# A third pair of PSUM banks for the relation products of the second edge stage

## The edit

The three banks' worth of ps_c, ps_d and ps_e are dealt out anew. Products go round three pairs (ps_a, ps_b, ps_c) in the order of tiles, so that a product waits for the masks of the product three tiles before, where it waited for the one two tiles before. Sums move to ps_d. Turned rows and rows of keys share ps_e: the rows of keys of a batch wait for the copy of its turned rows, and the next turn waits for the comparisons of those keys. As the pair of a tile depends on 4 b + j modulo 3, the loops of TensorE, VectorE and ScalarE are written out for 12 batches where they were for 4. The cut diff:

```diff
+TURNS = 12
+        y_ps = [ps_a, ps_b, ps_c]
+        sum_ps = ps_d
+        turn_ps = ps_e
...
 # VectorE
+            def rel_mask(b, w, j):
+                u = w % 2
...
-                                        ps_a[:].rearrange("p (r o) -> p r o", r=R)[:, rels],
+                                        y_ps[(w + j) % 3][:].rearrange("p (r o) -> p r o", r=R)[:, rels],
...
-            for b in range(SETS):
+            for b in range(TURNS):
                 rel_body(b, b)
-            with dve.Fori(SETS, NB - 9, SETS) as b:
-                for q in range(SETS):
-                    rel_body(b + q, q)
-            for b in range(NB - 6, NB + 1):
-                rel_body(b, b % SETS)
+            with dve.Fori(TURNS, NB - 25, TURNS) as b:
+                for w in range(TURNS):
+                    rel_body(b + w, w)
+            for b in range(NB - 14, NB + 1):
+                rel_body(b, b % TURNS)
...
 # ScalarE
-                nc.scalar.copy(r_T[u][:], ps_d[:]).then_inc(rT_ready, 1)
+                nc.scalar.copy(r_T[u][:], turn_ps[:]).then_inc(rT_ready, 1)
...
-                nc.scalar.copy(r_sum[w][:].rearrange("p j d -> p (j d)"), ps_c[:, 0:512]).then_inc(sum2, 1)
+                nc.scalar.copy(r_sum[w][:].rearrange("p j d -> p (j d)"), sum_ps[:]).then_inc(sum2, 1)
...
 # TensorE
             def rel_turn(b, q):
                 pe.wait_ge(rows_normal, b + 1)
-                if is_past(b, 1):
-                    pe.wait_ge(rT_ready, b)
+                rows_read = b if is_past(b, 1) else 1
+                pe.wait_ge(same2, rows_read)
+                pe.wait_ge(across2, rows_read)
                 for j in range(J):
-                    last = nc.tensor.transpose(ps_d[:, P * j:P * (j + 1)], hg[:, J * q + j, :], ident[:])
+                    last = nc.tensor.transpose(turn_ps[:, P * j:P * (j + 1)], hg[:, J * q + j, :], ident[:])
...
             def rel_rows(b, u):
                 pe.wait_ge(parts2, b + 1)
                 if is_past(b, 1):
-                    pe.wait_ge(same2, b)
-                    pe.wait_ge(across2, b)
+                    pe.wait_ge(rT_ready, b + 1)
...
-            def rel_product(b, u, j):
+            def rel_product(b, w, j):
+                u = w % 2
                 if j == 0:
                     pe.wait_ge(rT_ready, b + 1)
-                if is_past(b, 1) or j >= 2:
-                    pe.wait_ge((masked_even, masked_odd)[j % 2], J // 2 * b + j // 2)
-                    if j % 2 == 0:
-                        pe.wait_ge(masked_even_b, J // 2 * b + j // 2)
-                y = (ps_a, ps_b)[j % 2]
+                if j == 3:
+                    pe.wait_ge(masked_even, 2 * b + 1)
+                    pe.wait_ge(masked_even_b, 2 * b + 1)
+                elif is_past(b, 1) and j == 1:
+                    pe.wait_ge(masked_even, 2 * b)
+                    pe.wait_ge(masked_even_b, 2 * b)
+                elif is_past(b, 1):
+                    pe.wait_ge(masked_odd, 2 * b - 1 + j // 2)
+                y = y_ps[(w + j) % 3]
```

More of the change, by code:

```diff
@@ L914, in rel_repeats @@
                 dve.wait_ge(rows2_psum, b + 1)
-                nc.vector.tensor_tensor(r_same[u][:], ps_e[:].rearrange("p (j e) -> p j e", j=J),
+                nc.vector.tensor_tensor(r_same[u][:], turn_ps[:].rearrange("p (j e) -> p j e", j=J),
                                         r_edge[u][:, 0:J].unsqueeze(2).to_broadcast([P, J, P]), ALU.is_equal
@@ L919, in rel_repeats @@
                 by_pair = r_edge[u][:, 0:J].rearrange("p (k i) -> p k i", i=2)
-                nc.vector.tensor_tensor(r_across[u][:], ps_e[:].rearrange("p (k i e) -> p k i e", i=2, e=P)[:, :, 0],
+                nc.vector.tensor_tensor(r_across[u][:], turn_ps[:].rearrange("p (k i e) -> p k i e", i=2, e=P)[:, :, 0],
                                         by_pair[:, :, 1].unsqueeze(2).to_broadcast([P, J // 2, P]), ALU.is_equal
@@ L946, in rel_scatter_rows @@
                 nc.vector.tensor_copy(r_idx[q][:], r_key[q % 2]).then_inc(sidx2, 1)
-            def rel_mask(b, u, j):
+            def rel_mask(b, w, j):
+                u = w % 2
                 dve.wait_ge(hot2, b + 1)
@@ L968, in rel_add_up, with rel_body @@
                                         AX.X, ALU.add).then_inc(selected, 1)
-            def rel_body(b, q):
-                u = q % 2
+            def rel_body(b, w):
+                q, u = w % SETS, w % 2
                 if exists(b):
-                    rel_mask(b, u, 0)
+                    rel_mask(b, w, 0)
                 if exists(b - 1):
@@ L981, in rel_body @@
                     rel_add_up(b, u, 0)
-                    rel_mask(b, u, 2)
+                    rel_mask(b, w, 2)
                 if exists(b + SETS):
@@ L1236, in rel_mask, with rel_body @@
                 for q in range(0 if j % 2 == 1 else R // 2, R):
-                    last = nc.scalar.activation(by_rel[:, q], (ps_a, ps_b)[j % 2][:, D * q:D * (q + 1)], ACT.Copy,
+                    last = nc.scalar.activation(by_rel[:, q], y_ps[(w + j) % 3][:, D * q:D * (q + 1)], ACT.Copy,
                                                 scale=hot[u][:, j, q:q + 1])
                 last.then_inc((masked_even_b, masked_odd)[j % 2], 1)
-            def rel_body(b, q):
-                u = q % 2
+            def rel_body(b, w):
+                q, u = w % SETS, w % 2
                 if exists(b):
-                    rel_mask(b, u, 0)
-                    rel_mask(b, u, 1)
+                    rel_mask(b, w, 0)
+                    rel_mask(b, w, 1)
                 if exists(b + 2):
@@ L1254, in rel_body @@
                 if exists(b):
-                    rel_mask(b, u, 3)
+                    rel_mask(b, w, 3)
                 if exists(b + 2):
@@ L1263, in _ @@
             rel_turned(0, 0)
-            for b in range(SETS):
+            for b in range(TURNS):
                 rel_body(b, b)
[L1266 to L1270, removed]
+            with act.Fori(TURNS, NB - 25, TURNS) as b:
+                for w in range(TURNS):
+                    rel_body(b + w, w)
+            for b in range(NB - 14, NB + 1):
+                rel_body(b, b % TURNS)
             def last_body(n, u):
@@ L1480, in rel_rows @@
                 if is_past(b, 1):
-                    pe.wait_ge(same2, b)
-                    pe.wait_ge(across2, b)
+                    pe.wait_ge(rT_ready, b + 1)
                 for j in range(J):
-                    last = key_rows(ps_e[:, P * j:P * (j + 1)], r_parts[u], j)
+                    last = key_rows(turn_ps[:, P * j:P * (j + 1)], r_parts[u], j)
                 last.then_inc(rows2_psum, 1)
-            def rel_product(b, u, j):
+            def rel_product(b, w, j):
+                u = w % 2
                 if j == 0:
                     pe.wait_ge(rT_ready, b + 1)
-                if is_past(b, 1) or j >= 2:
-                    pe.wait_ge((masked_even, masked_odd)[j % 2], J // 2 * b + j // 2)
-                    if j % 2 == 0:
-                        pe.wait_ge(masked_even_b, J // 2 * b + j // 2)
-                y = (ps_a, ps_b)[j % 2]
+                if j == 3:
[7 more added lines that the diff above has]
+                y = y_ps[(w + j) % 3]
                 for a in range(2):
@@ L1507, in rel_sums, with rel_body @@
                 for j in range(J):
-                    last = nc.tensor.matmul(ps_c[:, P * j:P * (j + 1)], r_same[u][:, j, :], r_sel[u][:, j, :],
+                    last = nc.tensor.matmul(sum_ps[:, P * j:P * (j + 1)], r_same[u][:, j, :], r_sel[u][:, j, :],
                                             start=True, stop=(j % 2 == 1))
                     if j % 2 == 0:
-                        nc.tensor.matmul(ps_c[:, P * j:P * (j + 1)], r_across[u][:, j // 2, :],
+                        nc.tensor.matmul(sum_ps[:, P * j:P * (j + 1)], r_across[u][:, j // 2, :],
                                          r_sel[u][:, j + 1, :], start=False, stop=True)
                 last.then_inc(sum2_psum, 1)
-            def rel_body(b, q):
-                u = q % 2
+            def rel_body(b, w):
+                q, u = w % SETS, w % 2
                 if exists(b):
-                    rel_product(b, u, 0)
-                    rel_product(b, u, 1)
-                    rel_product(b, u, 2)
+                    rel_product(b, w, 0)
+                    rel_product(b, w, 1)
+                    rel_product(b, w, 2)
                 if exists(b + 1):
@@ L1525, in rel_body @@
                 if exists(b):
-                    rel_product(b, u, 3)
+                    rel_product(b, w, 3)
                 if exists(b + 1):
@@ L1531, in _ @@
             rel_turn(0, 0)
-            for b in range(SETS):
+            for b in range(TURNS):
                 rel_body(b, b)
[L1534 to L1538, removed]
+            with pe.Fori(TURNS, NB - 25, TURNS) as b:
+                for w in range(TURNS):
+                    rel_body(b + w, w)
+            for b in range(NB - 14, NB + 1):
```

(1 more changed line is left out.)

## The program it belongs to

```python
h = relu(layernorm(x));  x = x + edge_attention(h, src, dst, type3)   # first edge stage
h = relu(layernorm(x))                                                # 50,000 nodes x 128
hr = einsum('nd,rdo->rno', h, weight)                                 # 8 relations
msg = hr[edge_type, src]                                              # 50,000 edges
agg = segment_sum(msg, dst, 50000)
x = x + relu(agg + h @ self_loop_weight + bias)
```

## The kernel as it stood

| | before |
|---|---|
| median of 3 runs | 3487.73 us (3484.83 to 3492.42) |
| profiled execution, its own time | 3490.35 us |
| its span in the profile | 3488.2 us |
| busy over the whole span | PE 81%, DVE 83%, ACT 77%, POOL 74% |
| second edge stage | from about 1980 to 3215 us of the span |

### One profiled run, no edit

How to read it: one execution, slowest core, us unless ns; L and a number is a source line. 1 busy time by engine, 2 the same in 40 slices (tenths; PEclk the granted TensorE clock), 3 DMA queues, 4 the chain that set the end, 5 groups by cost and what they waited for, 6 DMA issues and landing times. The chain is left out here.

```text
span 3488.2 us, 112174 instructions
## 1 busy us (share of the span) xinstructions
PE 2819.7 (81%) x41360; PEld 2035.1 (58%) x41360; DVE 2901.1 (83%) x7825; ACT 2684.3 (77%) x6427; POOL 2577.1 (74%) x2030
## 2 busy tenths in 40 slices
PE   3799989899898988888886677778787877785776
PEld 2577777777777777767774334434443444343665
DVE  6688888888888888878884688888888888886998
ACT  4688888888888888878884677777777777775776
POOL 7777777787777777777773687888888888886332
PEclk9899999999999999999997899999999999998888
DMA  8644444444444444444443333333333333333787
GB/s 264 182 87 87 82 85 85 85 86 83 85 85 85 86 87 85 80 80 84 85 78 53 77 40 40 41 41 41 41 41 41 40 41 41 41 40 44 258 297 270
DMA packets 356661, 311.77 MB, mean 89 GB/s; under 512 B 61885, under 2 KB 315602, under 8 KB 355897
## 3 DMA queue, kind: packets, MB, share of 16 engines
q0 software_dynamic: 150528, 128.58, 26.2%
q1 hardware_dynamic: 203054, 180.37, 17.2%
q10 hardware_dynamic: 2954, 1.61, 0.2%
HBM read 156.06 MB, written 128.47 MB: 82 GB/s over the span
## 5 line engine op out<-in xcount | busy, mean ns | idle before, releaser
L504 POOL DMA_INDIRECT hg<-in_x,gather_idx x784 | 808.3, 1031 | 238.9 <-issue 237.4
L1496 PE MATMUL psum<-w_rel,hTs 128*128 128x512 f32 x784 | 400.0, 635 | 134.4 <-DVE own_sc L956 100.2
L1496 PE MATMUL psum<-w_rel,hTd 128*128 128x512 f32 x784 | 401.6, 636 | 119.9 <-DVE own_sc L956 90.6
L537 POOL DMA_INDIRECT hg<-x,g_idx x392 | 391.6, 999 | 130.1 <-issue 130.1
L1136 ACT COPY k_blk<-psum 32x1024 f32<-32x1024 f32 x392 | 393.6, 1004 | 73.2 <-PE psum L1330 62.0
L1123 ACT COPY a_blk<-a_turned 32x1024 f32<-32x1024 f32 x392 | 409.0, 1043 | 9.6
L1496 PEld LDWEIGHTS psum<-w_rel,hTs 128*128 128x128 f32 x784 | 137.3, 195 | 319.4 <-DVE own_sc L956 140.4
L1496 PEld LDWEIGHTS psum<-w_rel,hTd 128*128 128x128 f32 x784 | 137.2, 195 | 303.9 <-DVE own_sc L956 131.8
L1380 PE MATMUL psum<-a_blk,vT 128*32 128x128 f32 x6272 | 194.5, 276 | 126.9 <-issue 126.8
L1202 ACT ACTIVATE deviation<-mv,eps_col 128x4 f32<-128x4 f32 x98 | 29.2, 298 | 328.6 <-DVE mv L885 328.6
L1380 PEld LDWEIGHTS psum<-a_blk,vT 128*32 128x32 f32 x6272 | 170.7, 111 | 147.3 <-issue 147.3
(11 more groups left out here) (213 smaller groups left out, 8700.6 us busy)
## 6 DMA issues: line engine op xcount, KB each, us to landing
m_dense<-m_strip SPq DMA_DIRECT2D x1568, 32.0 KB
agg<-b_self SPq DMA_DIRECT2D x98, 256.0 KB
x<-in_x SPq DMA_DIRECT2D x20, 1250.0 KB
hg<-in_x,gather_idx POOLq DMA_INDIRECT x784
k_blk<-x SPq DMA_DIRECT2D x28, 448.0 KB, 3.8
a_blk<-x SPq DMA_DIRECT2D x28, 448.0 KB, 3.9
hg<-x,g_idx POOLq DMA_INDIRECT x392
own_sc<-agg SPq DMA_DIRECT2D x14, 448.0 KB, 4.5
```

Of the source, the lines that this page charges most:

```text
L504: nc.gpsimd.indirect_dma_start(hg[:, 2 * J * v + s, :], None, x, bass.IndirectOffsetOnAxis(ap=gather_idx[:, b, s:s + 1], axis=0)).then_inc ...
L537: nc.gpsimd.indirect_dma_start(hg[:, J * q + j, :], None, x1, bass.IndirectOffsetOnAxis(ap=g_idx[:, J * q + j:J * q + j + 1], axis=0)).the ...
L1496: last = nc.tensor.matmul(y[:, 512 * a:512 * (a + 1)], r_T[u][:, P * j:P * (j + 1)], w_rel[:, 4 * a:4 * (a + 1), :].rearrange("p r o -> p ...
```

## A guess before measuring

GpSimd's gathers and scatters were taken to bound the second edge stage; with none dropped, the terms summed to 0 us on the path, giving 3487 us, range 3475 to 3498 (faster 0.15, same 0.70, slower 0.15).

## Timing with the edit

Slower: a run takes 0.51% more time than it did.

The kernel became slower: 3510.94 us (median of 7 runs, 3503.93 to 3515.49) against 3492.42 us (7 runs, 3484.83 to 3498.95), a ratio of 1.0051 with a 95% interval from 1.0035 to 1.0067, that is some 18 us or half a per cent. The profiled executions have spans of 3488.2 us before and 3504.0 us after, 15.8 us apart, and all of that lies in the second edge stage: from GpSimd's first gather of the stage to the end of its last scatter it is 1300.2 us before (1919.15 to 3219.39) and 1317.0 us after (1913.46 to 3230.44).

A forecast was written before the change was run, and what follows sets the result against it.

The forecast's parts named there:

- GpSimd sets the pace of the stage: Second edge stage: four gathers and four scatters per batch of 512 edges keep GpSimd full, 12.9 us a batch.
- earlier products win nothing: TensorE's products in the second edge stage: ending their mask waits only lengthens waits elsewhere; about 235 us only were TensorE the bound.
- the way to slower that was named: Shared bank's chain outlasts VectorE's 1.3 us spare by 1 us a batch, adding 98 us, 3586 us; slower had chance 0.15.
- the sum of 0 us on the path: Second edge stage: the change's net effect was 0 us, plus or minus a few for stage start and 12 us for spans.
- three times as long a loop body to load: Written-out loops: listed among what the change adds, with no time of its own in the sum.
- spare 1.3 us a batch: VectorE's wait for GpSimd before the first statistics of gathered rows: 52.3 us in 39 batches, 1.3 us each.
- copies and sums reach GpSimd before it asks for them: Second edge stage: the products' masks, copies and sums already arrive before GpSimd needs them, so earlier products only lengthen other waits.
- the 1% by which a transfer's span on GpSimd may move (12 us): GpSimd's transfers in the second edge stage: spans may move by 1%, 12 us, a spread around the 0 us sum.
- GpSimd was full: In 500 us of the second edge stage GpSimd's gathers and scatters, with idle time among them, add up to 501.8 us.

## Afterwards

### Why the prediction was wrong

- That GpSimd sets the pace of the stage, and that earlier products win nothing, was right. TensorE's 254 us of idle time ahead of its products shrank to 1.7 us, and 500 us of the stage held 152 gathers where they had held 155; with the new banks alone, in loops of 4 batches, the kernel took 3505.4 us against the 3501.5 us that the kernel before took on the same chip, a ratio of 1.0009 (0.9995 to 1.0024). The same run speaks against the way to slower that was named, that the chain of turned rows and rows of keys in their shared bank starves GpSimd by 1 us a batch: the top of that interval is 8 us, under 0.1 us a batch.
- The step that failed is the sum of 0 us on the path. It named "three times as long a loop body to load" among what is added, and entered nothing for it without giving a reason. **The main cause of the slower time is that body: with the loops of TensorE, VectorE and ScalarE written out for 12 batches, the straight parts that this brings at both ends, and nothing else changed, the kernel took 3521.6 us against 3501.5 us, 1.0048 (1.0031 to 1.0066); the whole change measured 1.0051 (1.0035 to 1.0067).**
- It costs in two ways. At each turn of the long loop VectorE stands about 3.3 us where it stood 0.5 us; its spare 1.3 us a batch can't cover that, the sums come late, and GpSimd waits. The prediction had it that copies and sums reach GpSimd before it asks for them; after such a turn they don't. In the trace of the change these are five waits of 7.9 us in all, 6.4 us more than the usual 0.30 us each, out of the 8.0 us by which GpSimd's idle time ahead of scatters rose over the stage.
- And 26 batches became straight code, ahead of the loop and behind it, in place of 10. There VectorE reaches a multiply of two SBUF operands about 0.14 us sooner, so that it starts just ahead of a batch's second scatter, not just behind it, and the scatter waits for its end: 2.05 us in place of 1.6 us, in 26 batches where it was 8, and 19 of the 26 are in straight code. In other traces straight code stands out less: with the long loops alone 15 of its 26 batches have such a scatter and 27 of the loop's 72, with long straight parts alone 16 of 26 and 34 of 72. The prediction had allowed "the 1% by which a transfer's span on GpSimd may move (12 us)" as a spread around zero; it was 8.2 us, with a cause and a sign. (1% of GpSimd's spans in the stage before, 391.6 + 631.4 us, is 10 us, not 12.) Long straight parts alone, with loops of 4, took 3510.8 us against 3501.5 us, 1.0020 (1.0001 to 1.0039); two instructions of VectorE exchanged in the kernel before, so that the multiply comes 0.2 us sooner, took 3522.4 us, 1.0065 (1.0040 to 1.0090), with 84 of 98 second scatters over 1.8 us.
- That GpSimd was full was read as if it couldn't be disturbed. A full engine has no slack: a stop of another engine that exceeds that engine's own spare time, and a longer transfer, go into the end time. Here 8.2 us of longer scatters and 8.0 us of idle time make up nearly all of the 17 us by which the stage grew.
- The range went up to 3498 us, too low for these two terms. The first three runs of before, 3487.73 us, also lay 4.7 us under the median of all seven, 3492.42 us, and the prediction started from them.
- What stays open: how the 18 us divide between the two ways in each run; the 8.2 and 8.0 us are of one pair of traces. The number of long scatters inside loops of 4 differed between traces (of the 72 batches from 12 to 83, 4 in the kernel before, 24 with the new banks and 34 with long straight parts alone, the last two from other runs than the first), where the order of multiply and scatter hangs on 0.0 to 0.2 us. What sets that order in a loop was not isolated.

### What to carry to other kernels

A rotation whose period doesn't divide the loop (3 buffers, 4 tiles, 2 and 4 slots) is paid for in program length: look for an assignment that fits the old period, as the order a, b, c, b does here, before the loop is written out. When one engine is full, ask of a change not only what work it takes from that engine but which stops of the others it makes longer than their spare time. And where GpSimd's transfers set the pace, look at which instruction of VectorE runs when they start: 0.1 us of order between the two was worth 0.45 us a batch.

### What the runs showed of the hardware

- A scatter issued by GpSimd that started after a VectorE multiply of two SBUF operands (0.68 us) had begun ended 2.12 to 2.17 us after the start of that multiply, in the change and with the two instructions exchanged, but for four near-ties of 0.01 to 0.04 us in the latter; one that started first by 0.02 us or more took about 1.57 us. The Trainium skill, page "SBUF — State Buffer", section "SBUF: two separate sides", describes a pair of ports that VectorE and GpSimd share, held for a whole instruction by whichever starts first, among others by a VectorE operation with two SBUF inputs against a GpSimd operation that reads SBUF. The trace agrees for the scatter that comes second. It differs for the multiply that comes second: one that started 0.03 us after a scatter took 0.70 us, inside the scatter's 1.57 us, and didn't wait for its end.
- A turn of VectorE's loop cost up to 0.6 us with 4 batches in its body and 3.1 to 3.5 us with 12. From VectorE's 869 instructions in 400 us, at 12.9 us a batch, the bodies hold about 112 and 336 of those that the profile counts as busy, by estimate. The instruction queue moved 97 packets in the stage in place of 12, and 96 with the long loops alone. The Trainium skill, page "Runtime: NRT & Kernel Launch", section "Instruction fetch mechanics", says that a taken branch to a target outside the part of the program held on the engine makes it wait for a transfer of instructions. The stops and the packets agree with that; that the one waits for the other was not isolated.
- Straight code ran a little sooner than the same batch in a loop, 6.91 against 7.05 us over one stretch of VectorE's program. In the change 19 of the 26 long scatters lie there: running sooner cost time, by the order in which two engines started.
